# Block 0 of a windowed-attention layer: K, Q and reciprocals a step sooner, block 1's row operations and value groups at other steps

**Profile.** The page is one execution under the profiler, slowest core; times in us unless marked ns, Lnnn a source line. Parts: engine busy times, 40 slices in busy tenths (PEclk is TensorE's granted clock), DMA queues, the critical chain, the costliest instruction groups (busy, mean ns, idle before and its releaser), DMA issues.

```text
span 1595.5 us, 29559 instructions; the slowest of 8 cores (1593.5 to 1595.5 us)
## 1 busy us (share of the span) xinstructions
PE 1563.0 (98%) x8736; PEld 731.3 (46%) x8736; DVE 950.8 (60%) x1715; ACT 1077.0 (68%) x2130; POOL 822.8 (52%) x1234
## 2 busy tenths in 40 slices
PE   5899999999999999999999999999999999999998
PEld 2344444444444444454444444444444444444443
DVE  4756657466574745647566564665747566475474
ACT  4667776777656777777755777777675676777772
POOL 6336646346565554545546453564636645455263
PEclk9999999999999999999999999999999999999999
DMA  9986645644465373543646456344463736437232
GB/s 180 217 187 155 172 110 125 149 114 128 124 156 144 97 179 94 139 126 101 172 110 163 119 133 146 112 133 108 132 154 111 179 96 144 123 97 188 83 93 73
DMA packets 208707, 213.98 MB, mean 134 GB/s; under 512 B 139804, under 2 KB 140060, under 8 KB 208040
## 3 DMA queue, kind: packets, MB, share of 16 engines
q1 hardware_dynamic: 203368, 197.41, 48.2%
q0 software_dynamic: 5184, 14.68, 5.3%
HBM read 153.32 MB, written 37.75 MB: 120 GB/s over the span
## 4 chain that ended last, share of the span: by engine, by line
PE 96%; DVE 1%; ACT 1%; issue 1%; DMA 1%; SPq 0%; POOL 0%; DVEq 0%; ACTq 0%; POOLq 0%
PE dn L693 70%; PE oa L954 8%; PE ob L954 8%; PE sc L878 7%; PE sc L855 4%; DMA xres<-x 1%; ACT p L902 0%; DVE ofm L980 0%; DVE q L720 0%; ACT r L969 0%; ACT r L967 0%; SPq L187 0%; DVE ofm L977 0%; ACT r L970 0%; ACT xn L529 0%
## 5 line engine op out<-in xcount | busy, mean ns | idle before, releaser
L902 ACT ACTIVATE p<-sc,kbias_sb 128x256 bf16<-128x256 f32 (+3 forms) x1392 | 600.1, 529 | 305.5 <-PE sc L878 211.5
L693 PE MATMUL dn<-xnfm,wqk 128*128 128x512 bf16 x1920 | 449.6, 380 | 0.4 <-DVE u L804 0.4
L938 DVE TENSOR_TENSOR p<-p,tri_sb 128x512 bf16<-128x512 bf16 (+1 forms) x608 | 261.7, 432 | 111.9 <-ACT p L919 76.8
L787 POOL TENSOR_TENSOR u<-u,xres 128x256 f32<-128x256 f32 x240 | 170.4, 730 | 290.3 <-DVE u L804 261.0
L693 PEld LDWEIGHTS dn<-xnfm,wqk 128*128 128x128 bf16 x1920 | 179.3, 98 | 224.7 <-issue 28.2
L693 PE MATMUL dn<-wout_sb,ofm 128*128 128x512 bf16 x1024 | 241.8, 380 | 1.0 <-DVE xn L772 1.0
L693 PE MATMUL dn<-wv_sb,xnfm 128*128 128x512 bf16 x1024 | 242.1, 379 | 0.2 <-DVE k L720 0.2
L693 PE MATMUL dn<-wq_sb,xqfm 128*128 128x512 bf16 x960 | 226.9, 379 | 0.0
L954 PE MATMUL oa<-p,vst 128*128 128x256 bf16 (+3 forms) x896 | 219.8, 300 | 4.2 <-DVE ofm L980 3.3
L954 PE MATMUL ob<-p,vst 128*128 128x256 bf16 (+3 forms) x896 | 218.0, 300 | 0.0
L919 ACT ACTIVATE p<-sc 128x1024 bf16<-128x1024 f32 (+3 forms) x152 | 145.5, 958 | 67.5 <-PE sc L855 67.3
(11 more groups left out here) (85 smaller groups left out, 1600.7 us busy)
## 6 DMA issues: line engine op xcount, KB each, us to landing
wqk<-w2bf SPq DMA_DIRECT2D x224, 256.0 KB, 3.8
xres<-x SPq DMA_DIRECT2D x64, 512.0 KB, 5.9
xpre<-x SPq DMA_DIRECT2D x62, 512.0 KB, 5.3
out<-u SPq DMA_DIRECT2D x124, 256.0 KB, 2.7
wqk<-w POOLq DMA_DIRECT2D x16, 256.0 KB, 7.9
w2bf<-wqk SPq DMA_DIRECT2D x16, 256.0 KB, 7.5
wq_sb<-w POOLq DMA_DIRECT2D x8, 256.0 KB, 11.0
wv_sb<-wv POOLq DMA_DIRECT2D x2, 1024.0 KB, 15.0
```

The lines of the kernel that those rows point to most:

```text
L693: tok = P.op("tensor", lambda e, k=k: e.matmul(out=dn[b][:, :], lhsT=lhs(k), rhs=rhs(k), start=(k == 0), stop=(k == n - 1)), waits=(waits ...
L787: a = P.op("gpsimd", lambda e, q=q: e.tensor_tensor(out=u[:, 256 * q:256 * q + 256], in0=u[:, 256 * q:256 * q + 256], in1=buf[:, 512 * hal ...
L902: tok = P.op("scalar", lambda e, c0=c0, c1=c1, hp=hp, o=o: e.activation(out=pbuf[b % NPB][:, 512 * hp + c0:512 * hp + c1], in_=sc[b % 2][: ...
L938: mask_done[b] = P.op("vector", lambda e: e.tensor_tensor(out=pt, in0=pt, in1=m, op=ALU.mult), waits=[exp_done[b], c_tok])
```

**Starting point.**

| what | value |
|---|---|
| time, median of 3 runs | 1597.24 us |
| the profiled execution: its own time | 1597.13 us |
| the profiled execution: span of the slowest core | 1595.5 us (cores 1593.5 to 1595.5) |
| granted TensorE clock of the cores | 0.997 to 1.000 |
| TensorE matmul (PE) busy | 1563.0 us, 98% |
| ScalarE (ACT) busy | 1077.0 us, 68% |
| VectorE (DVE) busy | 950.8 us, 60% |
| GpSimd (POOL) busy | 822.8 us, 52% |
| chain that ended last | PE 96%, DVE 1%, ACT 1%, issue 1%, DMA 1% |

**Task.**

```python
def ref(x, w_in, w_out, weight_q, weight_scale, bias):   # x: 32 x 2048 x 1024, float32
    xn = layernorm(x)                                    # over the last axis, no gain
    # attention: 16 heads of 64; block of 512 queries sees its own and the previous block
    q, k, v = split(einsum('bse,fe->bsf', xn, w_in), 3)
    scores = q k^T / 8 + slope[h] * (qi - kj + 512)      # valid where 0 <= delta <= 512
    o = softmax(scores) v
    attn = einsum('bse,fe->bsf', o, w_out)
    # quantised dense layer on the same xn
    x_scale = max(amax(|xn|), 1e-6) / 127                # one for each row
    x_q = clip(round(xn / x_scale), -128, 127)
    ffn = (x_q @ weight_q^T) * x_scale * weight_scale + bias
    return x + attn + ffn
```

**Change tried.** In block 0, K and Q of pairs 3, 5 and 7 (issued in slots 2, 4 and 6) stand one step earlier, and so does Q of pair 6. Four value groups of block 1 (half 0) stand at (5,4), (6,3), (6,4) and (7,4); before, one stood at (7,4) and three in slot 0 of block 1. Block 1 gets a plan of its own for slots 0 to 2, with an empty first step in each. Statistics, normalisation and maxima of block 1's rows move by up to a slot. Those four value groups are copied by VectorE, not by ScalarE. In block 0 the reciprocals of every pair come at the sixth step after the pair's first, where those of pairs 0, 2, 4 and 6 came at the seventh.

```diff
@@ PLAN_0
     [None, ("K", 2, 0), ("Q", 2, 0), ("V", 1, 0), None],
-    [None, ("K", 3, 0), ("Q", 3, 0), ("V", 1, 1), None],
+    [("K", 3, 0), ("Q", 3, 0), None, ("V", 1, 1), None],
     [("V", 1, 2), ("K", 4, 0), ("Q", 4, 0), ("V", 1, 3), None],
-    [None, ("K", 5, 0), ("Q", 5, 0), None, None],
-    [None, ("K", 6, 0), None, ("Q", 6, 0), None],
-    [None, ("K", 7, 0), ("Q", 7, 0), None, None],
-    PLAN[7],
+    [("K", 5, 0), ("Q", 5, 0), None, None, None],
+    [None, ("K", 6, 0), ("Q", 6, 0), None, ("V+", 0, 0)],
+    [("K", 7, 0), ("Q", 7, 0), None, ("V+", 0, 1), ("V+", 0, 2)],
+    [("K+", 0, 0), ("Q+", 0, 0), ("K+", 1, 0), ("Q+", 1, 0), ("V+", 0, 3)],
 ]
+
+PLAN_1 = [
+    [None, ("V", 1, 0), ("V", 1, 1), ("K", 2, 0), ("Q", 2, 0)],
+    [None, ("V", 1, 2), ("F", 0, 0), ("K", 3, 0), ("Q", 3, 0)],
+    [None, ("V", 1, 3), ("P", 0, 0), ("K", 4, 0), ("Q", 4, 0)],
+] + PLAN[3:]
@@
-SECOND_STAT = {(1, 4): 0, (2, 1): 1, (2, 4): 2, (3, 2): 3}
-SECOND_NORM = {(2, 0): 0, (2, 2): 1, (3, 0): 2, (3, 3): 3}
-SECOND_AMAX = {(2, 2): 0, (2, 4): 1, (3, 2): 2, (3, 4): 3}
+SECOND_STAT = {(1, 4): 0, (2, 1): 1, (2, 4): 2, (3, 1): 3}
+SECOND_NORM = {(2, 0): 0, (2, 2): 1, (3, 0): 2, (3, 2): 3}
+SECOND_AMAX = {(2, 3): 0, (3, 0): 1, (3, 4): 2, (4, 0): 3}
@@ group_v, evac
-                s2 = P.op("scalar", lambda e: e.copy(
-                    out=vdst(t % 2, tc, half), in_=dn[b][:, :].rearrange("p (a h d) -> p a h d", a=4, h=2)),
-                    waits=[tok] + old)
+                src = dn[b][:, :].rearrange("p (a h d) -> p a h d", a=4, h=2)
+                if t == 1 and half == 0:
+                    s2 = P.op("vector", lambda e: e.tensor_copy(out=vdst(t % 2, tc, half), in_=src),
+                              waits=[tok] + old)
+                else:
+                    s2 = P.op("scalar", lambda e: e.copy(out=vdst(t % 2, tc, half), in_=src),
+                              waits=[tok] + old)
@@ main loop
-                        dense(t, LAST_SLOT[i] if t == NT - 1 and slot == 7 else (PLAN_0 if t == 0 else PLAN)[slot][i])
+                        dense(t, LAST_SLOT[i] if t == NT - 1 and slot == 7 else (PLAN_0 if t == 0 else PLAN_1 if t == 1 else PLAN)[slot][i])
@@
-                            den_plan[base + (6 if pp >= PAIR2 - 1 and pp % 2 else 7)] = (tp, pp, tok)
+                            den_plan[base + (6 if tp == 0 or pp >= PAIR2 - 1 and pp % 2 else 7)] = (tp, pp, tok)
```

**Estimate beforehand.** TensorE sets the time; at most about 11.5 us could be had. Gains of 4 us (Q), 1.5 us (normalisation) and 1.8 us (slow matmuls), less 1.3 us on ScalarE, gave 6 us: 1591.2 us, between 1587.5 and 1595.5 us.

**Outcome.** New time over old: 0.9956, so close to no change.

The kernel takes 1590.63 us (median of 6 runs), against 1597.58 us for the kernel before; the ratio is 0.9956 with a 95% interval of 0.9945 to 0.9967, that is 5 to 9 us saved, 7 us at the middle. The profiled execution took 1590.9 us, its slowest core 1589.3 us.

A forecast was written before the change was run, and what follows sets the result against it.

The forecast's parts named there:

- Block 1 and later are full, so only block 0's gaps can be had: TensorE's named waits total 0.4 us from 210 to 1560 us, but 8.7 us in block 0 between 55 and 101 us.
- Most of the 5.2 us of waits for Q should go, 4 us gained: Block 0, 55 to 101 us: TensorE's 5.2 us of waits for VectorE's Q copies shrink, gaining 4 us.
- Normalisation, 1.5 us gained: Block 0: of TensorE's 2.9 us waiting for the normalisation that frees the output banks, 1.5 us is gained.
- Value groups of block 1 fill empty steps: Block 0, slots 5 and 6: a little over 5 us of work goes into idle time, not added to the gain.
- Slow matmuls, 1.8 us of 2.8 us gained: Block 0, after two gaps: two groups of eight matmuls lose 2.8 us by running slowly; 1.8 us is gained.
- New waits on ScalarE, 1.3 us: Block 0, slots 3 and 4: with Q early, scores wait for ScalarE to free their bank, costing 1.3 us.
- Nothing later takes it back: After block 0: the 6 us gained stays, since TensorE is full from there to the end.
- The way to the other side: Block 1, reached some 5 us early: 5 us of new waits and 2 us of slow matmuls, 1598 us; slower given 0.05.

**Why the prediction was right in its number and wrong in its shares.**

The main cause of the 7 us is in what stood ahead of the normalisation that frees the output banks, on VectorE above all. Before, statistics and a maximum of the next block's rows and a copy of Q stood in VectorE's queue ahead of one such normalisation (TensorE waited 1.94 us for it), a maximum stood ahead of a copy of Q (1.59 us), and another normalisation waited for its reciprocal on ScalarE (1.00 us). Moving the row operations by one or two steps and bringing the reciprocals a step sooner saved 4.1 us alone (1593.43 against 1597.55 us, measured beside it), and undoing just these in the full change lost 3.9 us (1594.5 against 1590.6 us). Undoing the reciprocals alone lost about 1.3 of the 3.9 us (two runs), the row operations on top of it the other 2.6. K and Q a step earlier are the second part: 2.4 us with the rest in place.

The forecast was made by waits, the experiments undo parts of the change. Point by point:

- "Block 1 and later are full, so only block 0's gaps can be had": right. The stage from block 0's first value group to block 1's first projection fell from 104.5 to 106.8 us to 97.8 to 98.1 us, and the rest of the kernel did not gain.
- "Most of the 5.2 us of waits for Q should go, 4 us gained", less 1.3 us of new waits on ScalarE that early Q brings, 2.7 us net: all these waits went, but they were not worth that much by themselves. K and Q moved alone gave 1.0 us (1596.5 against 1597.5 us), which is not clear of the noise: TensorE reached the next wait sooner and stood there, 2.32 and 2.08 us for the normalisation and twice 1.76 us for ScalarE. With the normalisation early as well they were worth 2.4 us, near the forecast. Nor do all of these waits belong to K and Q: with K and Q put back at their old steps in the full change only 3.7 us return of the 6.4 us that a core without slow matmuls had before, since the row operations had taken 0.9 us from the wait in slot 2 and the value groups 1.8 us from the one in slot 6. The forecast saw the new waits on ScalarE, but not that the wait for the normalisation grows when the one before it goes.
- "Normalisation, 1.5 us gained": the term that is furthest off, too small. The wait seen before, 2.9 us, was only the part that the waits for Q left over; the part of the change that shortens it measured 3.9 to 4.1 us of time, since it also brought a Q copy forward (1.59 us of wait became 0.69 us) and spared slow matmuls. Even with all 1.8 us that the forecast counted for slow matmuls added to it, the term is 3.3 us.
- "Value groups of block 1 fill empty steps": they moved 5.2 us of matmuls and were worth 0.4 us, less than the measurement resolves. The stage holds these groups wherever they stand, so what counts is which wait gets shorter. They took away 2.1 us of waits in slots 5 and 6, brought 1.6 us on a mask that a value group had covered at its old place, and cost about 1.1 us in block 1. Without them four cores of the profiled execution had one slow run of matmuls of about 1.7 us; whether the groups prevent it is not shown. The forecast had rightly not added the 5 us, but set their work against the longest wait, 2.42 us, which K and Q remove without them.
- "Slow matmuls, 1.8 us of 2.8 us gained": about right for the core the forecast was made on. All slow groups are gone after the change, and before it the core with two of them was 2.0 us behind the core with none (106.52 against 104.50 us). The 2.8 us could not be had, since the first slow group shortened the wait for Q behind it from 2.42 to 1.18 us. By the same comparison they cost 2.0 to 2.3 us on three cores and 0.4 to 0.6 us on four.
- "New waits on ScalarE, 1.3 us": right in kind, too low, and in part elsewhere. 1.76 us are new in slot 4 of block 0, none in slot 3, and 0.87 us in slot 2 of block 1.
- "Nothing later takes it back": not quite. From the stage's end to the span's end the cores take about 1.1 us longer (1460.8 against 1459.7 us at the median); with the value groups every variant takes 1460.5 us or more on every core, without them at most 1460.5 us and 1459.7 us at the median. 0.87 us of it is the wait of the scores for an exponential in slot 2 of block 1. That its plan with empty first steps lets TensorE reach those scores before ScalarE has worked off its exponentials is argued, not tested alone.
- The way to the other side, waits for weight tiles or quantised rows some 5 us too early: none shows in any trace.

The errors in part cancelled, and that is luck: 0.3 to 1.7 us too much for K and Q with their waits on ScalarE, about 2.5 us too little for row operations and reciprocals, in which some of the 1.8 us for slow matmuls belongs. So the sum came to 6 us where 7 were measured, for partly the wrong reasons.

**What to carry to other kernels.**

In a stretch where TensorE has empty steps, waits can stand in series behind one another: here all 6.4 us of waits for Q went and the time fell by 1.0 us, since the next waits grew. So the sum of the waits is a bound on the gain and not the forecast. Parts that shorten different waits of the same chain can be worth more together (6.4 us for K and Q with row operations and reciprocals) than singly (1.0 and 4.1 us); the 1.3 us between are less than the 95% interval of one of these ratios. A slow group of matmuls in front of a wait costs less than its duration says, since the wait shrinks. Look in the queue of the releasing engine for what stands between the end of its input and the start of the awaited operation; work of the next stage that stands there is the first thing to move. Filling empty steps with work pays only where it stands inside a wait that still exists, and it can bring waits to the place it was taken from.

**What the runs showed of the hardware that was not expected.**

A mask that elsewhere takes 0.28 us took 3.76 us on VectorE while GpSimd ran additions and a scaling back to back. VectorE and then GpSimd, kernel after:

```profile
99.38 3.76 DVE L948 TENSOR_TENSOR p<-p,tri_sb 128x256 bf16<-128x256 bf16 x1
...
103.78 0.28 DVE L948 TENSOR_TENSOR p<-p,tri_sb 128x256 bf16<-128x256 bf16 x1
```

```profile
99.70 2.55 POOL L678 TENSOR_TENSOR xres<-xres,biasb_sb 128x256 f32<-128x256 f32 x4
102.24 0.76 POOL L660 TENSOR_SCALAR xqt<-xres,small 128x512 f32<-128x512 f32 x1
103.15 0.62 POOL L664 TENSOR_SCALAR xqt<-xqt 128x512 f32<-128x512 f32 x1 [0.15 <-POOL xqt L660]
```

The mask ends at 103.14 us, in the 0.15 us in which GpSimd stands still after five operations without a gap. The Trainium skill, "SBUF — State Buffer", section "Who interferes with whom", says that a VectorE operation with both inputs in SBUF contends with GpSimd's reads; the trace agrees, and the mask is of that kind. Its listed start, 99.38 us, lies 0.32 us before the first addition; spans on GpSimd are rough. The kernel before has the same delay: there the mask takes 3.30 us from 103.24 us on and ends at 106.54 us, in GpSimd's pause from 106.40 to 106.55 us, without a wait of TensorE for it; here TensorE waits 1.6 us. That the port is the cause was not tested by a run.
